# A kernel that waits for its routing scatters in groups, and moves four more of them behind the last unit's modulation

## The chip, the cores and the metric

The program runs on one core of a Trainium2 chip. The core has five engines with an instruction stream each: PE (matrix products), DVE and ACT (element-wise work), POOL (GpSimd: here element-wise work, and the DMAs whose addresses come from a tile) and SP (issues plain DMAs). They meet through semaphores: an instruction can wait until a semaphore has reached a count, and add to one when it is done; a DMA adds 16 to its semaphore when it has landed. The metric is the device time of one execution in microseconds (us), as the median of several runs.

## What is computed

The reference is one block of a network with adaptive layer norm on x of 8 x 1024 x 512: modulated layer norm, causal attention with 16 heads, a gated residual, a second modulated layer norm, and a feed-forward layer with one shared expert and 32 routed ones. The routing is what matters here:

```python
topk_idx, topk_w = route_tokens(scores, bias_corr)      # 4 experts per token
e_flat = topk_idx.reshape(-1)
oh = jax.nn.one_hot(e_flat, E, dtype=jnp.int32)
pos = jnp.take_along_axis(jnp.cumsum(oh, axis=0) - 1, e_flat[:, None], axis=1)[:, 0]
tok = jnp.repeat(jnp.arange(T), K)
valid = pos < CAP                                        # CAP = 256 per expert
xe = jnp.zeros((E, CAP, D), flat.dtype).at[e_flat, pos].set(flat[tok], mode='drop')
h = relu2(jnp.einsum('ecd,ehd->ech', xe, up_w))
ye = jnp.einsum('ech,edh->ecd', h, down_w)
...
routed = gathered.reshape(T, K, D).sum(axis=1).reshape(B, S, D)
shared = relu2(hidden_states @ shared_up_w.T) @ shared_down_w.T
return routed + shared
```

A token's place in its expert's list is a running count over all tokens before it, so the lists are complete only when the last token has been routed.

## The kernel before

The program runs in four stages: q, k and v of all tokens; attention; a stage per token (output projection, gated residual, second norm, routing, shared expert), called the unit stage here; and the routed experts, one after the other. The unit stage goes over 16 units of 512 tokens, two to a batch (`half` 0 and 1). Its loop is unrolled, each engine runs through its own list in the order in which the code writes it, and waits are semaphores; there is no scheduler.

What POOL does in the body of unit u, in this order: `modulate` of unit u + 1 (six element-wise operations on three of four tiles of `ffn_h`, lines 1880 and 1882, once DVE has normalised them on line 2051; PE turns the result for the next unit on line 2265, and SP stores it to `h_rows`); `normalise` of unit u + 2 (twelve operations on `ffn_o`, lines 1899 to 1904); and `scatter` of unit u. The scatter waits for `slot_done` (DVE's line 2156, which ends the choice of experts), and then issues 16 indirect DMAs on line 1928, one for each of the 4 tiles x 4 choices; each writes 128 pairs (token, weight) from `ffn_info` to the places in `slot_info` that `ffn_slot` names, and adds 16 to `scattered[half]` when landed. Places past an expert's capacity are out of bounds and dropped. Nothing on POOL waits for a scatter's landing. SP does: at the head of the body of unit u it waits until the scatters of unit u - 2 have landed (line 1813, `scattered[half]`), and then frees the tiles of that half; and at the end (line 1855) for all of them, before it loads `slot_info` back into `exp_info` (line 1856). From `exp_info` DVE reads the token lists (line 390 on), POOL gathers the first rows of `exp_xg` (line 384), and the experts begin. Each expert's result is added to `out` by two indirect DMAs (line 1489), of which each expert's wait for the expert's before.

The last two units are written in another order. `BEFORE_LAST` is 14. In unit 13 only the first `FILLED_EARLY` = 16 - `HELD_BACK` = 12 scatters are issued; the other four follow in the body of unit 14, behind the modulation of unit 15 (whose fourth tile POOL does too there, lines 1888 and 1890) and ahead of unit 14's own 16. Unit 15 has no unit behind it: its 16 scatters are the last thing POOL does in this stage. SP loads the first four experts' weights (lines 361 and 364, eight loads of 512 KB) in the body of unit 15, ahead of its last wait.

Of the kernel before, what the change touches and what calls it, by code (L numbers as in the profile page):

```python
# [23 lines left out]
UT = UNIT // P  # L24
HALVES = S // UNIT
NE, NGR, EPG = 32, 8, 4
TOPG, TOPK = 4, 4
# [1613 lines left out]
def project_programs(nc, x, o_dram, inv_dram, mod_dram, woT, bo, gateT, bias, upT, downT, h2_dram, info_dram, out, late, bridge, relay, e_upT, e_downT):  # L1641
# [6 lines left out]
    with ExitStack() as ctx:  # L1648
# [59 lines left out]
        consts, pool_own, mark = late.consts, late.pool_own, late.mark  # L1708
# [9 lines left out]
        h2_out, x_out, scattered = late.h2_out, late.x_out, late.scattered  # L1718
# [5 lines left out]
        SCATTERED_AHEAD = TOPK  # L1724
        CHOSEN_AHEAD, PLACED_AHEAD = {0: (2,), 1: (3,), 2: (4, 5)}, 4
        BEFORE_LAST = UNITS - 2
        PROJECTED_AT, HELD_BACK = 2, 4
        AT_ONCE = (PROJECTED_AT - 1, PROJECTED_AT, PROJECTED_AT + 1)
        FILLED_EARLY = UT * TOPK - HELD_BACK
        DOWN_AT = {0: 0, 1: 1, 3: 2, 4: 3}  # L1730
# [130 lines left out]
        def gpsimd(pool):  # L1861
# [47 lines left out]
            def body(b, half, more):  # L1909
                u = b * HALVES + half  # L1910
                if more:
                    modulate(*((b, 1) if half == 0 else (b + 1, 0)))
                if half == 0 and not (isinstance(b, int) and b == LAST) or half == 1 and more:
                    normalise(u + 2)
                if u == BEFORE_LAST:
                    modulate_last_tile()
                    scatter(u - 1, 1 - half, FILLED_EARLY, UT * TOPK)
                scatter(u, half, 0, FILLED_EARLY if u == BEFORE_LAST - 1 else UT * TOPK)
                if not more:
                    pool.wait_ge(up_done, CREDIT + UP * UNITS)  # L1920
                    pool.iota(relay.iota_i[:, :], pattern=[[1, NK]], base=0, channel_multiplier=0).then_inc(relay.iota_done, 1)

            def scatter(u, half, first, end):

                pool.wait_ge(slot_done, CREDIT + u + 1)
                pool.sem_inc(mark, 1)
                for j in range(first, end):
                    pool.indirect_dma_start(  # L1928
                        info_dram[:, :], bass.IndirectOffsetOnAxis(slot[half][:, j:j + 1].bitcast(U32), 0),
                        info[half][:, j, :], None, bounds_check=SLOTS - 1, oob_is_err=False).then_inc(scattered[half], 16)  # L1930
# [449 lines left out]
def build(nc, x, cT, wmod, wqkvT, bqk, bv, woT, bo, gateT, bias, sh_upT, sh_downT, e_upT, e_downT, out):  # L2380
    mod_dram = nc.dram_tensor("mod_rows", [NB + 1, 6, D], FP32, kind="Internal").ap()
    qk_dram = nc.dram_tensor("qk_parts", [4, NB * NG, P, S], FP32, kind="Internal").ap()
    v_dram = nc.dram_tensor("v_rows", [NB * NG, S, P], FP32, kind="Internal").ap()
    o_dram = nc.dram_tensor("o_parts", [NB * NG, P, S], FP32, kind="Internal").ap()
    inv_dram = nc.dram_tensor("inverse_totals", [NB * NG, S // UNIT, GH, UNIT], FP32, kind="Internal").ap()
    h2_dram = nc.dram_tensor("h2_rows", [T + CAP, D], FP32, kind="Internal").ap()
    info_dram = nc.dram_tensor("slot_info", [SLOTS, 2], FP32, kind="Internal").ap()
    with ExitStack() as ctx:
        relay = Relay(nc, ctx)
        late = Late(nc, ctx)  # L2390
        bridge = Bridge(nc, late, ctx)
        project = project_programs(nc, x, o_dram, inv_dram, mod_dram, woT, bo, gateT, bias, sh_upT, sh_downT, h2_dram, info_dram, out, late, bridge, relay, e_upT, e_downT)
        bridge.place(nc, ctx)

        def attention_of(before):
            return attention_programs(nc, x, qk_dram, v_dram, o_dram, inv_dram, mod_dram, woT, bo, gateT, sh_upT, bridge, before)

        run_stages(nc, x, cT, wmod, wqkvT, bqk, bv, mod_dram, qk_dram, v_dram, h2_dram, info_dram, out, bridge, attention_of, project)
# [32 lines left out]
```

## Time and profile before

| what | us |
|---|---|
| median of three runs | 2986.56 (2967.17 to 2988.97) |
| the profiled execution | 3004.07 |
| its span, first to last instruction | 3002.1 |
| unit stage, first to last scatter | 1778.67 to 2694.15 |
| experts, from the first gather to the end | 2698.51 to 3002.1 |

The profile is one execution, some 17 us above the median of the runs. Its page gives busy time by engine, the chain of work that ended last, the costliest groups of instructions and the DMA queues; other views are the timeline of one engine, who waited for whom, busy time by windows, and DMA packets by queue in a window. Queue q0 is POOL's (scatters, gathers, adds), q1 is SP's. In a timeline row the idle time of the engine ahead of an instruction stands in brackets, with what ended it. On POOL the time of an indirect DMA's row is that of issuing it, not of its landing. Times of a PE matmul's end are modelled.

### The profile page before, as it was taken

How to read it: one execution, taken by the hardware profiler on the slowest of the kernel's cores; microseconds unless marked ns; L12 is line 12 of the kernel's file. 1: busy time of each engine (PE TensorE's matmuls, PEld its weight loads, DVE VectorE, ACT ScalarE, POOL GpSimd, SP SyncE). 2: the span in 40 equal slices, each digit the busy share in tenths (PEclk: the TensorE clock that was granted, in tenths of full speed). 3: DMA queues.
4: the chain of work that ended last, by engine and by line, in shares of the span. 5: the costliest groups of instructions: out<-in, count | busy, mean ns of one | idle time of the engine just before them, and what ended most of it. 6: DMA issues, size and time to landing. Idle time of an engine off the chain costs nothing. (4 is left out here: it accounts for less than half of the span.)

```text
span 3002.1 us, 49807 instructions
## 1 busy us (share of the span) xinstructions
PE 2888.5 (96%) x16480; PEld 2162.3 (72%) x16480; DVE 2177.5 (73%) x5342; ACT 1343.4 (45%) x2436; POOL 1841.3 (61%) x1079
## 2 busy tenths in 40 slices
PE   8999999999999999999999989999999999989996
PEld 5788888766666666666666677777777788768785
DVE  6555555688788878877888587877778777856774
ACT  2222222166666666666666532233322233226774
POOL 1333222277888788888887255766656666655664
PEclk9999999999999999999999999999999999999998
DMA  7555555756655665556555433232232322228996
GB/s 254 200 195 197 189 182 182 231 121 139 139 121 116 137 136 127 116 132 138 131 115 135 129 96 102 95 102 85 82 102 82 111 90 81 88 77 241 241 246 120
DMA packets 281948, 420.53 MB, mean 140 GB/s; under 512 B 48463, under 2 KB 132687, under 8 KB 281742
## 3 DMA queue, kind: packets, MB, share of 16 engines
q1 hardware_dynamic: 259214, 384.22, 45.2%
q0 software_dynamic: 22528, 33.72, 5.9%
q8 instruction: 109, 1.79, 0.3%
q14 instruction: 97, 0.79, 0.1%
HBM read 263.38 MB, written 153.01 MB: 139 GB/s over the span
## 5 line engine op out<-in xcount | busy, mean ns | idle before, releaser
L247 DVE CUSTOM_DVE_ANT_0 att_ps_s<-att_ps_s,att_causal 128x512 f32<-128x512 f32 (+1 forms) x992 | 469.0, 502 | 173.6 <-PE att_ps_s L1304 169.7
L1166 ACT ACTIVATE att_pt<-att_ps_p 128x512 f32<-128x512 f32 (+1 forms) x1024 | 524.2, 588 | 140.2 <-PE att_ps_p L1389 107.1
L1304 PE MATMUL att_ps_s<-att_ks,att_qs 96*128 96x512 f32 x1488 | 511.7, 371 | 2.2 <-DVE att_lower L253 0.6
L1386 PE MATMUL att_ps_p<-att_qs,att_ks 98*128 98x512 f32 (+3 forms) x1536 | 495.8, 363 | 8.6 <-ACT att_pt L1166 7.8
L1098 POOL TENSOR_TENSOR att_pt<-att_pt 128x1024 f32<-128x1024 f32 (+2 forms) x153 | 331.2, 2164 | 161.1 <-PE att_ps_o L1330 139.5
L1105 POOL TENSOR_TENSOR att_gathered<-att_gathered,att_pt 128x2048 f32<-128x2048 f32 (+1 forms) x92 | 388.1, 4219 | 7.2
L1928 POOL DMA_INDIRECT slot_info<-ffn_info,ffn_slot x256 | 279.6, 1092 | 115.5 <-issue 76.5
L253 DVE TENSOR_REDUCE att_lower<-att_ps_s 128x1 f32<-128x512 f32 x496 | 338.9, 683 | 5.2 <-PE att_ps_s L1304 5.2
L1386 PEld LDWEIGHTS att_ps_p<-att_qs,att_ks 98*128 98x128 f32 x1536 | 270.7, 190 | 81.0 <-issue 34.3
L1304 PEld LDWEIGHTS att_ps_s<-att_ks,att_qs 96*128 96x128 f32 x1488 | 273.3, 189 | 75.0 <-DVE att_rowmax L247 28.5
L577 POOL TENSOR_TENSOR qkv_x<-qkv_x,qkv_mod 128x512 f32<-128x512 f32 x60 | 83.6, 1393 | 368.4 <-DVE qkv_x L671 368.4
L1330 PE MATMUL att_ps_o<-att_pt,att_vs 128*32 128x512 f32 (+3 forms) x3072 | 267.6, 489 | 0.0
L2245 PE MATMUL ffn_ps_m<-ffn_dn_hi,ffn_a_hi 128*128 128x512 f32 x512 | 208.0, 406 | 4.0 <-DVE ffn_att L145 2.5
L1880 POOL TENSOR_TENSOR ffn_h<-ffn_h,ffn_mod 128x512 f32<-128x512 f32 x45 | 70.2, 1560 | 227.8 <-DVE ffn_h L2051 227.8
L1330 PEld LDWEIGHTS att_ps_o<-att_pt,att_vs 128*32 128x32 f32 x3072 | 90.1, 109 | 157.8 <-issue 117.0
L2245 PE MATMUL ffn_ps_m<-ffn_hT_hi,ffn_up_hi_first 128*128 128x512 f32 x512 | 202.9, 396 | 0.0
L2245 PE MATMUL ffn_ps_m<-ffn_dn_hi,ffn_a_lo 128*128 128x512 f32 x512 | 201.7, 394 | 0.0
L840 PE MATMUL qkv_ps_m<-qkv_hT_hi,qkv_w_hi 128*128 128x512 f32 x512 | 200.0, 391 | 1.4 <-DVE qkv_hT_lo L676 1.4
L2245 PE MATMUL ffn_ps_m<-ffn_dn_lo,ffn_a_hi 128*128 128x512 f32 x512 | 201.4, 393 | 0.0
L2245 PE MATMUL ffn_ps_m<-ffn_hT_hi,ffn_up_lo_first 128*128 128x512 f32 x512 | 200.7, 392 | 0.0
L2245 PE MATMUL ffn_ps_m<-ffn_hT_lo,ffn_up_hi_first 128*128 128x512 f32 x512 | 200.7, 392 | 0.0
L840 PE MATMUL qkv_ps_m<-qkv_hT_hi,qkv_w_lo 128*128 128x512 f32 x512 | 199.4, 389 | 0.0
(313 smaller groups left out, 6725.6 us busy)
## 6 DMA issues: line engine op xcount, KB each, us to landing
att_qs<-qk_parts SPq DMA_DIRECT2D x96, 512.0 KB, 6.8
att_ks<-qk_parts SPq DMA_DIRECT2D x96, 512.0 KB, 12.7
qk_parts<-qkv_out_hi SPq DMA_DIRECT2D x128, 256.0 KB, 2.2
qk_parts<-qkv_out_lo SPq DMA_DIRECT2D x128, 256.0 KB, 2.4
qkv_x<-x SPq DMA_DIRECT2D x16, 1024.0 KB, 5.5
v_rows<-qkv_out_v SPq DMA_DIRECT2D x64, 256.0 KB, 2.3
att_vs<-v_rows SPq DMA_DIRECT2D x32, 512.0 KB, 16.2
o_parts<-att_o SPq DMA_DIRECT2D x64, 256.0 KB, 7.7
```

The lines of the kernel that those rows point to most:

```text
L247: dve.tensor_tensor_reduce(part, part, self.causal[:, UNIT - (c1 - c0):UNIT], scale=1.0, scalar=MASKED, op0=ALU.add, op1=ALU.max, accum_ou ...
L253: dve.reduce_max(under[:, low:low + 1], part, axis=AX.X).then_inc(self.max_done, 1)
L577: pool.tensor_tensor(xt, xt, mod[:, 1, :], ALU.mult).then_inc(mul_done, 1)
L840: last = pe.matmul(ps_m[n % BANKS][:, :], w_part[:, k, (n % NG) * P:(n % NG + 1) * P], h_part[:, k, :], start=k == 0 and a + c == 0, stop= ...
L1098: pool.tensor_tensor(into, into, tile(c)[:, :, col:UNIT], ALU.add).then_inc(add_done, 1)
L1105: pool.tensor_tensor(into, into, tile(c)[:, :, col:UNIT], ALU.add).then_inc(add_done, 1)
L1166: act.activation(tile(c)[:, h, col:UNIT], ps_p[(NPROB * prev.g + n) % NP][:, col:UNIT], ACT.Exp, scale=float(HD) ** -0.5).then_inc(exp_don ...
L1304: pe.matmul(bank("s", cur.g, i)[:, 0:c1 - c0], qs[cur.slot][0:STACK, h, t * P:(t + 1) * P], ks[cur.slot][0:STACK, h, c0:c1], start=True, s ...
L1330: last = pe.matmul(ps_o[h * HD:(h + 1) * HD, col:UNIT], vs[group.slot][:, kt, h * HD:(h + 1) * HD], tile(c)[:, h, col:UNIT], start=kt == 0 ...
L1386: last = pe.matmul(part[:, i * (UNIT - col):(i + 1) * (UNIT - col)], ks[prev.slot][:, h + i, kt * P:(kt + 1) * P], qs[prev.slot][:, h + i, ...
L1928: pool.indirect_dma_start(info_dram[:, :], bass.IndirectOffsetOnAxis(slot[half][:, j:j + 1].bitcast(U32), 0), info[half][:, j, :], None, b ...
L2245: last = pe.matmul(bank, a[m], c[n], start=i + j == 0, stop=i + 1 == len(pairs) and j == 2)
```

## The change

Two things are changed. `HELD_BACK` goes from 4 to 8, so that unit 13 issues 8 scatters in its own body and 8 in that of unit 14. And `scatter` waits, ahead of every fourth of a unit's scatters but the first (ahead of the ninth alone in units 14 and 15), until all the unit's scatters before it have landed. The wait is on POOL.

```diff
-        PROJECTED_AT, HELD_BACK = 2, 4
+        PROJECTED_AT, HELD_BACK = 2, 8
         AT_ONCE = (PROJECTED_AT - 1, PROJECTED_AT, PROJECTED_AT + 1)
         FILLED_EARLY = UT * TOPK - HELD_BACK
...
                 pool.wait_ge(slot_done, CREDIT + u + 1)
                 pool.sem_inc(mark, 1)
+                at_once = 4 if u < BEFORE_LAST else 8
                 for j in range(first, end):
+                    if j and j % at_once == 0:
+                        pool.wait_ge(scattered[half], 16 * (UT * TOPK * (u // HALVES) + j))
+                        pool.sem_inc(mark, 1)
                     pool.indirect_dma_start(
                         info_dram[:, :], bass.IndirectOffsetOnAxis(slot[half][:, j:j + 1].bitcast(U32), 0),
                         info[half][:, j, :], None, bounds_check=SLOTS - 1, oob_is_err=False).then_inc(scattered[half], 16)
```

POOL's list at a unit of the first thirteen (here unit 12, `half` 0), from the scatters to the first operation of the next modulation; names are tiles, the bracket is the semaphore waited for. Before:

```order
L1928 DMA slot_info<-ffn_info0,ffn_slot0 8192x2 [waits ffn_slot]
L1928 DMA slot_info<-ffn_info0,ffn_slot0 8192x2 x15
L1880 TENSOR_TENSOR ffn_h2<-ffn_h2,ffn_mod 128x512 [waits ffn_norm]
L1882 TENSOR_TENSOR ffn_h2<-ffn_h2,ffn_mod 128x512 [waits ffn_mul]
```

and now (four lines were added above, so line 1928 is 1932):

```order
L1932 DMA slot_info<-ffn_info0,ffn_slot0 8192x2 [waits ffn_slot]
L1932 DMA slot_info<-ffn_info0,ffn_slot0 8192x2 x3
L1932 DMA slot_info<-ffn_info0,ffn_slot0 8192x2 [waits ffn_scattered0]
L1932 DMA slot_info<-ffn_info0,ffn_slot0 8192x2 x3
L1932 DMA slot_info<-ffn_info0,ffn_slot0 8192x2 [waits ffn_scattered0]
L1932 DMA slot_info<-ffn_info0,ffn_slot0 8192x2 x3
L1932 DMA slot_info<-ffn_info0,ffn_slot0 8192x2 [waits ffn_scattered0]
L1932 DMA slot_info<-ffn_info0,ffn_slot0 8192x2 x3
L1880 TENSOR_TENSOR ffn_h2<-ffn_h2,ffn_mod 128x512 [waits ffn_norm]
L1882 TENSOR_TENSOR ffn_h2<-ffn_h2,ffn_mod 128x512 [waits ffn_mul]
```

The 16 scatters and what stands behind them keep their places; three of the 16 now wait for landings. POOL's list from the end of the last modulation (line 1890) to the end of the stage: the scatters that unit 13 (tiles 1) held back, those of unit 14 (tiles 0) and of unit 15 (tiles 1). Before:

```order
L1890 TENSOR_TENSOR ffn_h2<-ffn_h2,ffn_mod 128x512 [waits ffn_dve_own]
L1928 DMA slot_info<-ffn_info1,ffn_slot1 8192x2 [waits ffn_slot]
L1928 DMA slot_info<-ffn_info1,ffn_slot1 8192x2 x3
L1928 DMA slot_info<-ffn_info0,ffn_slot0 8192x2 [waits ffn_slot]
L1928 DMA slot_info<-ffn_info0,ffn_slot0 8192x2 x15
L1928 DMA slot_info<-ffn_info1,ffn_slot1 8192x2 [waits ffn_slot]
L1928 DMA slot_info<-ffn_info1,ffn_slot1 8192x2 x15
L1921 IOTA exp_iota_i 128x9 [waits ffn_up]
```

and now:

```order
L1890 TENSOR_TENSOR ffn_h2<-ffn_h2,ffn_mod 128x512 [waits ffn_dve_own]
L1932 DMA slot_info<-ffn_info1,ffn_slot1 8192x2 [waits ffn_slot,ffn_scattered1]
L1932 DMA slot_info<-ffn_info1,ffn_slot1 8192x2 x3
L1932 DMA slot_info<-ffn_info1,ffn_slot1 8192x2 [waits ffn_scattered1]
L1932 DMA slot_info<-ffn_info1,ffn_slot1 8192x2 x3
L1932 DMA slot_info<-ffn_info0,ffn_slot0 8192x2 [waits ffn_slot]
L1932 DMA slot_info<-ffn_info0,ffn_slot0 8192x2 x7
L1932 DMA slot_info<-ffn_info0,ffn_slot0 8192x2 [waits ffn_scattered0]
L1932 DMA slot_info<-ffn_info0,ffn_slot0 8192x2 x7
L1932 DMA slot_info<-ffn_info1,ffn_slot1 8192x2 [waits ffn_slot]
L1932 DMA slot_info<-ffn_info1,ffn_slot1 8192x2 x7
L1932 DMA slot_info<-ffn_info1,ffn_slot1 8192x2 [waits ffn_scattered1]
```

Eight of unit 13's scatters stand behind the modulation in place of four, and units 14 and 15 have one wait each, ahead of their ninth. No other engine's list is changed.

## Rows read from the trace of the kernel before

**Rows 1.** The page: span, and shares of the chain that ended last, by engine.
```profile
span 3002.1 us, 49807 instructions
...
DMA 6%; issue 3%; POOL 1%; PE 0%; ACT 0%; POOLq 0%; DVE 0%; DVEq 0%; ACTq 0%
```
**Rows 2.** Chain that ended last, in order of time: start us, us, what.
```profile
2692.85 1.30 POOL slot_info L1928
...
2725.08 7.15 DMA out<-exp_y,exp_tok_add
...
2733.24 0.31 POOL out L1489
```
**Rows 3.** Windows: length, busy of PE, PEld, DVE, ACT, POOL, PEclk, DMA share, GB/s.
```profile
2652.20:2655.80 3.60, 3.60 (x18) 2.98 (x17) 3.21 (x12) 0.65 (x2) 2.76 (x3) 1.00 1.09 339
...
2663.80:2668.00 4.20, 3.79 (x13) 3.00 (x13) 1.45 (x3) 3.27 (x6) 0.00 (x0) 0.50 0.02 4
...
2465.00:2525.00 60.00, 59.20 (x283) 47.91 (x282) 48.10 (x102) 19.23 (x34) 40.68 (x34) 1.00 0.34 105
```
**Rows 4.** Who waited for whom, 1770 to 2720 us: total us, times, longest.
```profile
PE ffn_ps_t L2265 <- POOL ffn_h L1882: 17.6, 9, 3.9
...
POOL ffn_h L1880 <- DVE ffn_h L2051: 195.1, 14, 18.5
```
**Rows 5.** Timeline of POOL, unit 11: start us, us, instruction, idle ahead.
```profile
2465.17 1.03 POOL L1928 DMA_INDIRECT slot_info<-ffn_info,ffn_slot  x1 [1.22 <-DVE ffn_slot L2156]
...
2486.44 0.97 POOL L1928 DMA_INDIRECT slot_info<-ffn_info,ffn_slot  x1 [0.30 <-issue]
2499.95 1.51 POOL L1880 TENSOR_TENSOR ffn_h<-ffn_h,ffn_mod 128x512 f32<-128x512 f32 x1 [12.54 <-DVE ffn_h L2051]
```
**Rows 6.** DMA packets of POOL's queue between 2694.70 and 2695.00 us: packets, MB, share.
```profile
q0 software_dynamic: 32, 0.00, 8.0%
```
**Rows 7.** Timeline of DVE, units 11 to 15: start us, us, instruction.
```profile
2492.22 0.69 DVE L147 TENSOR_TENSOR ffn_att<-ffn_att,ffn_mod 128x512 f32<-128x512 f32 x1
...
2598.36 0.69 DVE L147 TENSOR_TENSOR ffn_att<-ffn_att,ffn_mod 128x512 f32<-128x512 f32 x1
...
2670.51 0.18 DVE L2156 SCALAR_TENSOR_TENSOR ffn_slot<-ffn_place,ffn_over 128x16 int32<-128x16 f32 x1
```
**Rows 8.** Timeline of POOL, units 13 to 15: start us, us, instruction, idle ahead.
```profile
2598.15 0.97 POOL L1928 DMA_INDIRECT slot_info<-ffn_info,ffn_slot  x1 [0.31 <-issue]
...
2609.08 1.52 POOL L1880 TENSOR_TENSOR ffn_h<-ffn_h,ffn_mod 128x512 f32<-128x512 f32 x1 [4.42 <-DVE ffn_h L2051]
...
2621.22 1.52 POOL L1928 DMA_INDIRECT slot_info<-ffn_info,ffn_slot  x1 [0.16 <-issue]
...
2625.59 0.98 POOL L1928 DMA_INDIRECT slot_info<-ffn_info,ffn_slot  x1 [0.30 <-issue]
2639.29 1.34 POOL L1928 DMA_INDIRECT slot_info<-ffn_info,ffn_slot  x1 [12.73 <-DVE ffn_slot L2156]
...
2650.24 0.97 POOL L1928 DMA_INDIRECT slot_info<-ffn_info,ffn_slot  x1 [0.30 <-issue]
2651.51 0.97 POOL L1928 DMA_INDIRECT slot_info<-ffn_info,ffn_slot  x1 [0.30 <-issue]
...
2661.47 0.97 POOL L1928 DMA_INDIRECT slot_info<-ffn_info,ffn_slot  x1 [0.30 <-issue]
2671.54 0.99 POOL L1928 DMA_INDIRECT slot_info<-ffn_info,ffn_slot  x1 [9.10 <-DVE ffn_slot L2156]
...
2683.51 0.97 POOL L1928 DMA_INDIRECT slot_info<-ffn_info,ffn_slot  x1 [0.30 <-issue]
```
**Rows 9.** DMA packets by queue between 2465 and 2471.3 us, POOL's.
```profile
q0 software_dynamic: 128, 0.00, 1.5%
```
**Rows 10.** DMA packets by queue between 2639 and 2655.8 us, SP's queue and POOL's.
```profile
q1 hardware_dynamic: 2138, 2.65, 53.8%
q0 software_dynamic: 256, 0.00, 1.1%
```

## The prediction

> **What bounds the kernel now.** I read the page first: a span of 3002.1 us, in a profiled execution of 3004.07, and a chain that ended last of which DMA, issue and POOL are nearly all that is named [rows 1]. So PE's high busy share is not the whole story, and I asked where that chain runs. In order of time it starts with unit 15's last scatters on POOL, goes through the reload of the list and the first gathers to the first expert, and then from add to add: a landing of 7.15 us, then POOL's next add [rows 2]. The adds wait for each other, so whatever delays the first expert delays the end by as much. Up to the last unit it is different. There PE is busy 59.20 of 60.00 us in a unit [rows 3], and what it waits for from POOL is the modulation, 17.6 us in nine waits [rows 4]; POOL in turn waits 195.1 us in 14 pieces for DVE's normalised rows ahead of that modulation. A POOL that is later by less than one of those pieces delays nobody. So three things are to be found out: what a wait costs POOL, how much room it has in each unit, and what a later end of unit 15's scatters costs.
>
> **What one wait costs.** The change adds 43 waits that hold: three in each of units 0 to 12 (39), one in the first half of unit 13's scatters, one in its second half, one each in units 14 and 15. A 44th, ahead of unit 13's ninth scatter, finds landings some 20 us old. Today scatters follow each other with 0.30 us between the end of one and the start of the next [rows 5]. With a wait, that gap becomes the landing of the last one, and POOL's waking. The landing: the last scatter's issue ends at 2692.85 + 1.30 = 2694.15 [rows 2], and its 32 packets lie between 2694.70 and 2695.00 [rows 6], so it lands 0.55 to 0.85 us after its end. The waking: DVE's slots are ready at 2670.51 + 0.18 = 2670.69 [rows 7], the scatter that waits for them starts at 2671.54 [rows 8], 0.85 later; an add waits for a DMA that landed at 2725.08 + 7.15 = 2732.23 and starts at 2733.24 [rows 2], 1.01 later. So a wait costs 0.55 + 0.85 - 0.30 = 1.10 us at least and 0.85 + 1.01 - 0.30 = 1.56 at most; I take 1.4. It cannot be nothing, since the wait is reached ahead of the landing.
>
> The nearest rule is about that landing. The Trainium skill, page "DMA: Bandwidth & Descriptors", section "Anatomy of one DMA — SWDGE (gpsimd) path", gives a DMA of this kind a fixed time of about 2.0 us, most of it the write's receipt, longest when the target is HBM. With its 2.0 us for the landing, as an estimate, a wait would cost 2.0 + 0.85 - 0.30 = 2.6 us, and the sum below would be 2.6 instead of 1.4. The trace's 0.85 at most speaks against that when the DMA queues are quiet.
>
> **Units 0 to 12.** Three waits are 4.2 us (3.3 to 4.7). Behind them on POOL stand the modulation and, after it, the normalisation that PE's projection needs. In unit 11 POOL idles 12.54 us between its last scatter and the modulation, waiting for DVE [rows 5]; that is the shortest such piece in the thirteen units. 8 us stay, so the cost is nothing. The landings there may be slower while SP's load still runs, but in unit 11 four scatters' 128 packets are through by 2471.3 beside it [rows 9]. The later scatters now lie beside DVE's gated residual. In unit 13 they do so already: the scatter at 2598.15 runs beside DVE's multiply at 2598.36, which takes 0.69, as the one at 2492.22 does with no scatter beside it [rows 7, 8]. So DVE loses nothing there that a row shows.
>
> **Unit 13.** The first half is now eight scatters and one wait. The eighth ended at 2598.15 + 0.97 = 2599.12 [rows 8]; with 1.4 that is 2600.5, 8.5 us ahead of the modulation at 2609.08, where today 4.42 are left. The second half starts at 2621.22 as before. Four scatters ended at 2625.59 + 0.98 = 2626.57; four more at 1.28 (0.97 and the gap of 0.30) and one wait are 5.1 + 1.4, so it ends at 2633.1. Unit 14's slots let the next scatter start at 2639.29, after 12.73 us of idleness [rows 8]. 6 us stay: nothing.
>
> **Unit 14.** Its wait falls where SP loads 4 MB of expert weights. DMA queues are full in that stretch (share 1.09 from 2652.20 on, 0.02 after 2663.80) [rows 3], and landings are slow: eight scatters' 256 packets have gone by 2655.8 beside 2138 of SP's [rows 10], though the eighth ended at 2650.24 + 0.97 = 2651.21 [rows 8]. So the ninth starts no later than 2655.8 + 1.01 = 2656.8 instead of 2651.51. The last eight took from 2651.51 to 2661.47 + 0.97, 10.93 us, so they end at 2667.7. Unit 15's scatters start at 2671.54, when the slots are there. Of 9.10 us of idleness 3.8 stay: nothing, but it is the narrowest place.
>
> **Unit 15.** Here is no cover. The ninth scatter comes at 2683.51, 0.30 after the eighth's end; with a wait it comes 1.4 later, and so do the last landing, the reload, the gathers and the first expert. Nothing else becomes late in its place.
>
> **The sum** is 0 + 0 + 0 + 1.4 us: 3004.07 would become 3005.5, and on the median of the runs 2986.56 + 1.4 = **2988.0 us**. I see no term on the other side: holding back four more scatters takes them from a place where POOL had 4.42 us to spare already.
>
> **Rivals.**
> *The waits overrun in every unit (slower).* If landings in units 0 to 12 took as long as beside the weight loads, a wait would cost 5.3 us (2656.8 less 2651.51), three 15.9, which is 3.4 more than unit 11's 12.54. With some 3.4 us in 13 units PE would wait 44 us longer for the modulation, and the run would take 3032. It decides from 12.54 / 3 = 4.2 us for a wait on. For it speaks only that SP's loads reach into the scatters' first third; against it, the 128 packets that were through in time [rows 9]. 4 in 100.
> *Unit 14's wait overruns.* If its eighth scatter lands only when the loads are over, at 2663.8, the last eight run from 2664.8 to 2675.7, and unit 15's scatters start 2675.7 + 0.3 - 2671.54 = 4.5 us late: 1.4 + 4.5 is 2992.5. The loads' place beside the scatters could shift so. 10 in 100.
> *Scatters and loads stand in each other's way, and the wait parts them.* From 2652.20 to 2655.80 ACT is busy 0.65 of 3.60 us in the last unit's work [rows 3]; if the scatters among the loads are a cause, holding eight back could give up to the wait's own 5.3 us: 2986.56 + 1.4 - 5.3 = 2982.7. No row names the scatters as the cause, and their 256 packets are few beside 2138. 8 in 100.
> *The waits do nothing* (the landing is always there first): 2986.6. The 0.55 us at least between a scatter's end and its packets speaks against it. 5 in 100.
> *A gain of more than 1%* would need 30 us. All that PE idles in a unit is 0.80 us in unit 11's 60 [rows 3], 13 in 16 units, so the unit stage has not that much to give even if all of it were the scatters' doing. 3 in 100, for what I don't see.
>
> **How the numbers follow.** The forecast has 70 in 100. A measurement of this kernel can tell about 1%, 30 us, from no change. The forecast and the second to fourth rivals lie within it (93), the gain above it is faster (3), the overrun in every unit slower (4). The range: the cases within 1% lie between 2982.7 and 2992.5, but the three runs of one kernel lie between 2967.17 and 2988.97, and the profiled execution at 3004.07, so what a median can be is set by that spread: 2966 (the lowest run) to 3002 (the highest case and some 10 us of spread).
>
> **What would show it.** In the new profile: gaps of 1.4 to 1.9 us (0.30 + 1.10 to 1.56) between every fourth and fifth scatter in units 0 to 12, and POOL's idleness ahead of the modulation down by about 4 us, to 8 or more; PE's waits for the modulation as before; 5 us ahead of unit 14's ninth scatter; 1.7 us ahead of unit 15's ninth, and 1.4 us more from the first to the last of its scatters. I am wrong if POOL reaches a modulation after DVE, if unit 15's scatters start on POOL's account and not on that of the slots, or if the experts' part is shorter or longer by more than a few us.

## The result, and the profile after

The changed kernel took 2967.34 us (median of 22 runs) where the kernel before took 2982.46 beside it (22 runs): a ratio of 0.995, 95% interval 0.9936 to 0.9965, some 15 us less. The forecast was 1.4 us more. That 2967.34 still lies in the stated range (2966 to 3002) is luck: the range's lower end came from the spread of the runs, not from anything that would make the kernel faster. A later measurement of the same two gave 2967.11 against 2979.60, a ratio of 0.9967 (0.9953 to 0.9982).

The profiled execution of after took 2974.38 us, with a span of 2972.5. First its page: the span, and the chain that ended last by engine, to be held against [rows 1]. PE stands in it now with 2%, DMA with 5%.

```profile
span 2972.5 us, 49851 instructions
...
DMA 5%; issue 2%; PE 2%; POOL 1%; POOLq 0%; DVE 0%; DVEq 0%
```

Cut at ACT's first relu of unit 1, at that of unit 14, and at the first gather of the experts, the two traces compare so:

| stretch | before, us | after, us | difference |
|---|---|---|---|
| up to unit 1 | 1775.63 | 1782.28 | +6.65 |
| units 1 to 13 | 809.78 | 769.95 | -39.83 |
| units 14 and 15, to the first gather | 113.10 | 110.08 | -3.02 |
| experts | 303.59 | 310.19 | +6.60 |
| span | 3002.1 | 2972.5 | -29.6 |

The first and the last stretch differ as much between two traces of one kernel (a second trace of after has 1774.66 for the first, a second trace of before 312.0 for the last). What is left is units 1 to 13. The 39.83 us there are the difference of two single executions, though: the traced one of before took 3004.07 us, longer than any of its 22 runs (the longest took 2994.19), and that of after 2974.38, 7 us above its median. Between the medians the change is worth 15 us. The view by windows answers [rows 3], over all thirteen units (columns: us, busy time of PE, of PE's weight loads, DVE, ACT, POOL with the number of instructions, the granted clock, DMA share, GB/s). Before:

```profile
1775.63:2585.41 809.78, 779.85 (x3667) 627.97 (x3667) 627.81 (x1327) 252.78 (x444) 525.92 (x443) 0.99 0.30 93
```

After:

```profile
1782.28:2552.23 769.95, 769.95 (x3667) 625.95 (x3667) 628.46 (x1328) 252.01 (x444) 520.24 (x444) 1.00 0.31 98
```

After, PE is busy without a gap: each of the thirteen units takes 59.23 us. Before, they took 60.2 to 67.2 us; 29.93 us of them PE was idle, and its busy time is 9.90 us longer than after. The waits of after in this stretch answer [rows 4] (engine, line, what it waited for: us in total, times, longest). PE has no row at all.

```profile
POOL ffn_h L1880 <- DVE ffn_h L2055: 89.1, 13, 8.2
POOL slot_info L1932 <- DMA slot_info<-ffn_info,ffn_slot: 79.3, 39, 3.7
...
ACT ffn_relu L1985 <- PE ffn_ps_m L2249: 42.9, 40, 1.1
ACT ffn_relu L1985 <- DVE ffn_a_lo L2190: 42.4, 35, 2.1
```

POOL's timeline around a wait, and ahead of the modulation, in one unit of after answers [rows 5] (start, us, engine, line; in brackets the idle time ahead and what ended it):

```profile
2440.82 1.14 POOL L1932 DMA_INDIRECT slot_info<-ffn_info,ffn_slot  x1 [0.30 <-issue]
2443.93 0.97 POOL L1932 DMA_INDIRECT slot_info<-ffn_info,ffn_slot  x1 [1.98 <-DMA slot_info<-ffn_info,ffn_slot]
...
2462.15 0.97 POOL L1932 DMA_INDIRECT slot_info<-ffn_info,ffn_slot  x1 [0.30 <-issue]
2470.09 1.52 POOL L1880 TENSOR_TENSOR ffn_h<-ffn_h,ffn_mod 128x512 f32<-128x512 f32 x1 [6.96 <-DVE ffn_h L2055]
```

A wait costs 1.98 - 0.30 = 1.68 us, and 6.96 us stay ahead of the modulation. The last three units on POOL answer [rows 8]:

```profile
2565.53 1.19 POOL L1932 DMA_INDIRECT slot_info<-ffn_info,ffn_slot  x1 [0.30 <-issue]
2575.94 1.53 POOL L1880 TENSOR_TENSOR ffn_h<-ffn_h,ffn_mod 128x512 f32<-128x512 f32 x1 [9.22 <-DVE ffn_h L2055]
...
2599.22 1.03 POOL L1932 DMA_INDIRECT slot_info<-ffn_info,ffn_slot  x1 [0.30 <-issue]
2606.19 1.34 POOL L1932 DMA_INDIRECT slot_info<-ffn_info,ffn_slot  x1 [5.95 <-DVE ffn_slot L2160]
...
2624.00 0.97 POOL L1932 DMA_INDIRECT slot_info<-ffn_info,ffn_slot  x1 [5.92 <-DMA slot_info<-ffn_info,ffn_slot]
...
2634.37 0.97 POOL L1932 DMA_INDIRECT slot_info<-ffn_info,ffn_slot  x1 [0.30 <-issue]
...
2646.95 1.76 POOL L1932 DMA_INDIRECT slot_info<-ffn_info,ffn_slot  x1 [1.99 <-DMA slot_info<-ffn_info,ffn_slot]
...
2657.95 0.17 POOL L1921 IOTA exp_iota_i<- 128x9 int32 x1
2662.31 0.99 POOL L384 DMA_INDIRECT exp_xg<-h_rows,exp_tok_get  x1 [4.19 <-issue]
```

Unit 14's wait took 5.92 us, and unit 15's first scatter (2634.37) stands 0.30 behind unit 14's last one: it starts on POOL's account, where before 9.10 us were idle. The slots it needs were ready 4.85 us before: DVE's row, to be held against the last of [rows 7], is

```profile
2629.34 0.18 DVE L2160 SCALAR_TENSOR_TENSOR ffn_slot<-ffn_place,ffn_over 128x16 int32<-128x16 f32 x1
```

so that they came 77.3 us behind ACT's first relu of unit 14, and 85.3 in before.

So the waits cost about what was forecast, and something else gave back far more. The question for the runs was what.

### The profile page after: what moved, and what is told of

It reads as the page before. It is cut to its first block and busy times, and to the rows that moved or that the text cites. A ratio compares the mean times of both kernels' runs of the same rounds, so it can differ in the third digit from the quotient of the medians.

```text
span 2972.5 us, 49851 instructions
## 1 busy us (share of the span) xinstructions
PE 2886.9 (97%) x16480; PEld 2167.9 (73%) x16480; DVE 2182.2 (73%) x5342; ACT 1344.1 (45%) x2436; POOL 1841.0 (62%) x1079
## 5 line engine op out<-in xcount | busy, mean ns | idle before, releaser
L1932 POOL DMA_INDIRECT slot_info<-ffn_info,ffn_slot x256 | 270.0, 1055 | 177.9 <-DMA slot_info<-ffn_info,ffn_slot 91.2
L840 PE MATMUL qkv_ps_m<-qkv_hT_lo,qkv_w_hi 128*128 128x512 f32 x512 | 199.3, 389 | 0.0
```

The costliest lines, as they stand in the source:

```text
L840: last = pe.matmul(ps_m[n % BANKS][:, :], w_part[:, k, (n % NG) * P:(n % NG + 1) * P], h_part[:, k, :], start=k == 0 and a + c == 0, stop= ...
L1932: pool.indirect_dma_start(info_dram[:, :], bass.IndirectOffsetOnAxis(slot[half][:, j:j + 1].bitcast(U32), 0), info[half][:, j, :], None, b ...
```

## The experiments

Ten new kernels ran, and the kernel before and the changed kernel once more, in three groups of four; each group ran on one chip with runs of the kernel before beside it. The kernel before itself differed between groups: 2978.88 in the first, 3016.02 in the second (9 runs, 3006.61 to 3023.92), 2979.60 in the third. I put that down to the chip when I wrote the expectations of the third group; but the second and the third ran on the chip of the same number, so what made the second different is not known. All kernels together, with what one trace of each shows of units 1 to 13 (the time is the median of all runs, and beside the traces of before it is that of the runs of their group):

| kernel | units 1 to 13, us | of them at 59.2 to 59.3 | time, us | ratio to before beside it (95%) |
|---|---|---|---|---|
| before, first trace | 809.8 | 0 | 2982.46 | |
| before, second trace | 815.5 | 1 | 3016.02 | |
| after | 769.9 | 13 | 2967.34 | 0.995 (0.9936 to 0.9965) |
| after, second trace | 769.9 | 13 | 2967.11 | 0.9967 (0.9953 to 0.9982) |
| waits alone | 769.9 | 13 | 2970.32 | 0.9964 (0.9945 to 0.9982) |
| eight held back alone | 780.1 | 10 | 2984.66 | 1.003 (1.0007 to 1.0052) |
| increments for waits | 858.1 | 0 | 3053.21 | 1.0252 (1.0224 to 1.028) |
| row moved later | 816.6 | 0 | 3009.93 | 1.0106 (1.0077 to 1.0135) |
| POOL's own stop | 769.9 | 13 | 2967.65 | 0.9839 (0.981 to 0.9868) |
| waits by eights | 770.3 | 12 | 2970.54 | 0.9853 (0.983 to 0.9876) |
| eight scatters a unit | 784.5 | 7 | 2971.40 | 0.9862 (0.9835 to 0.989) |
| waits, none in the last two | 770.0 | 13 | 2968.69 | 0.9969 (0.9956 to 0.9983) |
| own stop, none in the last two | 769.9 | 13 | 2968.03 | 0.9963 (0.9946 to 0.9979) |
| longer row | 783.9 | 5 | 2981.87 | 1.0005 (0.9985 to 1.0024) |

### The waits without the other half of the change

```diff
-        PROJECTED_AT, HELD_BACK = 2, 8
+        PROJECTED_AT, HELD_BACK = 2, 4
```

> The waits as in the changed kernel, but only four of unit 13's scatters held back, as before. Theory A (a long unbroken row of scatters delays PE's up columns in every unit, and the waits break the row): units 1 to 13 take 59.23 us each as in the changed kernel's trace, the up columns come 2.72 us apart, and the time is within 4 us of the changed kernel's 2967. Rival C (the gain is that of holding back eight in the last two units): units take 60.2 to 62.9 us as before, and the time is that of the kernel before, 2982.

Measured 2970.32 us, and 59.23 us in every unit. The waits alone make the gain: 8.6 us beside the kernel before, and within 4 us of the changed kernel.

### The other half without the waits

The kernel before, with the same line changed from 4 to 8.

> Eight of unit 13's scatters held back, and no waits. Theory A, and rival B (not the length of the row counts, but which scatters fall on DVE's one-hot operations, 13.5 to 16.2 us behind the first up column): units take 60.2 to 62.9 us as before, the time is within 4 us of the kernel before, 2982. Rival C: about 2967 as the changed kernel.

Measured 2984.66 us, no gain (0.07 to 0.52% slower). Rival C falls. But the trace spoke against theory A, too: with rows of 16 unbroken scatters, ten of thirteen units took 59.23 us.

```profile
1776.02:2556.16 780.14, 773.77 (x3667) 626.80 (x3667) 632.12 (x1327) 251.91 (x443) 523.97 (x442) 1.00 0.31 97
```

The late units are units 1, 2 and 8 (66.70, 59.84 and 61.33 us). In units 2 and 8 no up column is late; there DVE waits 0.72 us, and 0.66 and 1.33, for tiles of PE's projection, for which it doesn't wait in unit 10, one of 59.23 us. So an unbroken row allows late units and doesn't force them; with the waits I saw none in any trace.

### Increments in place of the waits

```diff
                     if j and j % at_once == 0:
-                        pool.wait_ge(scattered[half], 16 * (UT * TOPK * (u // HALVES) + j))
-                        pool.sem_inc(mark, 1)
+                        for _ in range(18):
+                            pool.sem_inc(mark, 1)
```

> In each place of a wait POOL runs 18 semaphore increments instead (about 1.2 us by the 0.06 us at which such instructions follow each other), so that the scatters stand about where the changed kernel has them, but nothing waits for a landing. If the landing itself counts (A1): units take 60.2 to 62.9 us, time 2982. If only the gap in the row counts (A2), or only which scatters fall on DVE's one-hot operations (B): units take 59.23 us, time about 2967.

It didn't make the pause that was meant: the scatters still follow each other 0.30 us apart, since POOL's instruction front runs through the increments (0.08 us apart at the first stop) while earlier scatters are still being issued. So it tells nothing about landing against gap, and every theory missed it. What it did was worse than before, 3053.21 us. ACT in unit 4 shows where (relu and what it waited for; two of its eight relus):

```profile
1994.35 0.60 ACT L1985 ACTIVATE ffn_relu<-ffn_ps_m 128x512 f32<-128x512 f32 x1 [3.16 <-remote]
...
2004.35 0.60 ACT L1985 ACTIVATE ffn_relu<-ffn_ps_m 128x512 f32<-128x512 f32 x1 [8.37 <-remote]
```

Two up columns that PE makes 2.72 us apart are seen by ACT 10.00 us apart. "Remote" in this view is a semaphore for which the profile has no nearer releaser; here it is PE's `up_done`. PE itself was held, too. Its largest row of waits in units 1 to 13 names none: "issue" is time in which an engine waited for nothing that the profile shows.

```profile
PE ffn_ps_m L2249 <- issue: 24.5, 46, 1.7
```

### The row moved behind the next unit's choice of experts

```diff
                 pool.sem_inc(mark, 1)
+                if u < BEFORE_LAST - 1:
+                    pool.wait_ge(sel_done, CREDIT + u + 2)
+                    pool.sem_inc(mark, 1)
                 for j in range(first, end):
```

> The kernel before, with the 16 scatters of units 0 to 12 in one unbroken row that starts only when DVE has done the next unit's one-hot operations (some 13 us later). Theory A: the row is as long as before, so PE is still delayed in each unit by 1 to 4 us, at a later place; 2982 or more, also since the scatters now end less than 2 us ahead of the modulation. Rival B: nothing falls on the one-hot operations, the up columns come 2.72 us apart and units take 59.23 us, up to 1 us more where the modulation comes late: 2967 to 2980.

Measured 3009.93 us. No up column came late, as rival B has it, but the units took 59.6 to 65.9 us, as theory A has it: the lateness moved with the row. In unit 5 the row stood on POOL from

```profile
2037.17 1.42 POOL L1931 DMA_INDIRECT slot_info<-ffn_info,ffn_slot  x1 [18.15 <-DVE ffn_sel L2124]
...
2057.72 0.97 POOL L1931 DMA_INDIRECT slot_info<-ffn_info,ffn_slot  x1 [0.30 <-issue]
```

and DVE, which follows PE's projection tile by tile, got through three of its tiles without a wait and then stood still for the fourth:

```profile
2050.53 0.69 DVE L151 BATCH_NORM_STATS2 ffn_stats<-ffn_x 128x6 f32<-128x512 f32 x1
2053.15 0.69 DVE L145 TENSOR_TENSOR ffn_att<-ffn_ps_m,ffn_bo 128x512 f32<-128x512 f32 x1 [1.92 <-remote]
```

That is a signal of PE's that comes late, but it is not what the time went to. PE never waits for POOL or DVE in units 1 to 13 of this trace; its one row of waits, and one of the pauses in unit 5, are

```profile
PE ffn_ps_m L2248 <- issue: 25.9, 44, 1.5
```

```profile
2058.10 0.40 PE L2248 MATMUL ffn_ps_m<-ffn_dn_lo,ffn_a_hi 128*128 128x512 f32 x1 [0.81 <-issue]
```

So here PE itself stops between its matmuls about the end of the row. Of the 46.7 us that units 1 to 13 take more than in after, PE is idle in 26.4, and its busy time is 20.3 longer (790.26 us against 769.95).

Rival B (coincidence with the one-hot operations) falls with this and with the run of eight scatters below.

### POOL stops for work of its own, not for a landing

The second group took up what was learnt: A became theory D (POOL's instruction front must be stopped inside the row), against E (the landing counts).

```diff
+            stops = []
...
                     if j and j % at_once == 0:
-                        pool.wait_ge(scattered[half], 16 * (UT * TOPK * (u // HALVES) + j))
+                        stops.append(j)
+                        pool.iota(earlier_i[:, :, :], pattern=[[1, NGR], [-1, NGR]], base=0, channel_multiplier=0).then_inc(pool_own, 1)
+                        pool.wait_ge(pool_own, CREDIT + 4 + len(stops))
                         pool.sem_inc(mark, 1)
```

> The runs so far: with unbroken rows the up columns are late in some units and not in others; with the waits in none. In the trace POOL's instruction front (the small register moves) runs through the whole row some 10 us ahead of the scatters' issue, and at each wait it stands. Here POOL stops in each place of a wait for a small iota of its own (0.2 us), which is done as soon as the four scatters ahead of it are issued, not when they have landed. Theory D (it is the front that must be stopped, the landing doesn't matter): units 1 to 13 take 59.23 us, the up columns come 2.72 us apart, time 2964 to 2972. Rival E (it is the number of transfers under way, so the landing matters): some or all units take 60 to 63 us, time 2975 to 2985.

Measured 2967.65 us where the kernel before took 3016.02 beside it, and 59.23 us in all thirteen units. POOL's timeline at one stop:

```profile
1848.09 1.15 POOL L1936 DMA_INDIRECT slot_info<-ffn_info,ffn_slot  x1 [0.30 <-issue]
1849.23 0.24 POOL L1933 IOTA ffn_earlier_i<- 128x64 int32 x1
1850.32 0.99 POOL L1936 DMA_INDIRECT slot_info<-ffn_info,ffn_slot  x1 [0.85 <-issue]
```

The next scatter comes 1.08 us behind the last one's end, where the wait for a landing takes 1.98. In units 1 to 13 the landing doesn't matter, and E falls. D came out as expected, but it isn't shown against its nearest rival: a stop leaves a gap in the row as well (1.08 us in place of 0.30), and the run that was to make a gap without a stop made none.

### Waits by eights

```diff
-                at_once = 4 if u < BEFORE_LAST else 8
+                at_once = 8
```

> Waits by eights in all units, eight held back. Theories D and E alike say that rows of eight do nearly as well, since the late columns of before fall behind the ninth scatter: no late column, units of 59.23 us, time 2964 to 2970. If a row must be shorter than eight: some units of 60 to 63 us, time 2972 to 2982.

Measured 2970.54 us. Rows of eight do nearly as well, not quite: a late column shows in units 2, 8, 11 and 13 (a step of 3.47 to 5.13 us from the relu of column 4 to that of column 5, usually 2.7; columns are counted from 0), of which only unit 8 got longer, by 0.37 us. In the six traces with rows of four there is none.

### Eight scatters in place of sixteen

```diff
-        FILLED_EARLY = UT * TOPK - HELD_BACK
+        FILLED = 8
+        FILLED_EARLY = FILLED - HELD_BACK
```

with `FILLED` in place of `UT * TOPK` where scatters are issued or waited for.

> The kernel before with only the first eight of each unit's 16 scatters; half of the list is left unfilled (the experts then get fewer tokens, at the same size). Theories D and E: the row ends before the columns that came late, no late column, units of 59.23 us, and unit 15's scatters end 10 us earlier: 2982 less 15 and less 10, 2957. If the late columns don't come from the scatters: some or all units of 60 to 63 us, time 2972.

Measured 2971.40 us, 14 us above what D and E gave, and a miss for both. Time and units are those of the other case, but the scatters are the cause all the same: a row of eight with no stop in it does hold columns up, in every other unit (61.5 to 61.9 us in units 3, 5, 7, 9, 11 and 13), and where stops come every four, none is late. It is also the clearest sight of the mechanism. POOL's last scatter in unit 3, and what it does next:

```profile
1905.14 0.97 POOL L1929 DMA_INDIRECT slot_info<-ffn_info,ffn_slot  x1 [0.30 <-issue]
1933.14 1.52 POOL L1881 TENSOR_TENSOR ffn_h<-ffn_h,ffn_mod 128x512 f32<-128x512 f32 x1 [27.03 <-DVE ffn_h L2052]
```

ACT's relus of columns 3, 4 and 5 in the same unit:

```profile
1901.97 0.60 ACT L1982 ACTIVATE ffn_relu<-ffn_ps_m 128x512 f32<-128x512 f32 x1 [1.08 <-PE ffn_ps_m L2246]
...
1907.64 0.60 ACT L1982 ACTIVATE ffn_relu<-ffn_ps_m 128x512 f32<-128x512 f32 x1 [4.04 <-PE ffn_ps_m L2246]
...
1909.58 0.60 ACT L1982 ACTIVATE ffn_relu<-ffn_ps_m 128x512 f32<-128x512 f32 x1 [0.30 <-DVE ffn_a_lo L2187]
```

Column 4 is seen 1.53 us behind the last scatter's end (1905.14 + 0.97 = 1906.11), 2.95 us late. Column 5 is used 1.94 us behind it, and what that relu waited for is DVE, not PE. PE takes 2.72 us for a column, so column 5's product cannot have been delayed by what delayed column 4's: PE went on, and what came late is the signal. The semaphore records of this trace say it outright (some columns of other units have no record; unit 3 has all eight): `up_done` rises for columns 4 and 5 at 13.87 and 13.99 us from the first relu, 0.12 apart, and for columns 6 and 7 at 16.35 and 19.07, on time. By PE's own rows, whose ends are modelled, columns 4 and 5 were done at 10.90 and 13.62.

### The kernel before, once more

> The kernel before once more, for its trace alone. If late columns are the kernel's fixed state: all units from 1 to 13 take 60 to 63 us as in the first trace. If they come and go from one execution to the next (D and E): some units take 59.23 us with columns 2.72 us apart, and the time goes with the number of late units.

This trace (3018.73 us) has one unit of 59.23 us; the others take 60.2 to 67.9. So late units come and go from one execution to the next, and in this one nearly all were late. Its waits in units 1 to 13, beside those of after shown above (the rows on PE come from the same view of PE alone):

```profile
POOL ffn_h L1880 <- DVE ffn_h L2051: 197.6, 13, 21.5
...
ACT ffn_relu L1981 <- PE ffn_ps_m L2245: 52.4, 41, 4.4
...
ACT ffn_relu L1981 <- remote: 47.2, 16, 6.3
```

```profile
PE ffn_ps_t L2265 <- POOL ffn_h L1882: 17.8, 11, 3.8
PE ffn_ps_t L2265 <- DVE ffn_hT_lo L2014: 9.3, 8, 1.2
```

and ACT's relus of columns 4 to 7 in unit 2:

```profile
1847.06 0.60 ACT L1981 ACTIVATE ffn_relu<-ffn_ps_m 128x512 f32<-128x512 f32 x1 [1.08 <-DVE ffn_a_lo L2186]
...
1851.42 0.60 ACT L1981 ACTIVATE ffn_relu<-ffn_ps_m 128x512 f32<-128x512 f32 x1 [2.72 <-remote]
...
1853.70 0.60 ACT L1981 ACTIVATE ffn_relu<-ffn_ps_m 128x512 f32<-128x512 f32 x1 [0.64 <-PE ffn_ps_m L2245]
...
1858.04 0.60 ACT L1981 ACTIVATE ffn_relu<-ffn_ps_m 128x512 f32<-128x512 f32 x1 [2.70 <-remote]
```

where after has, column 4 to 5 in unit 2:

```profile
1852.44 0.60 ACT L1985 ACTIVATE ffn_relu<-ffn_ps_m 128x512 f32<-128x512 f32 x1 [1.08 <-PE ffn_ps_m L2249]
...
1855.16 0.60 ACT L1985 ACTIVATE ffn_relu<-ffn_ps_m 128x512 f32<-128x512 f32 x1 [1.08 <-PE ffn_ps_m L2249]
```

The last column of that unit of the kernel before is seen 21.92 us behind its first, in after 19.37. From there the delay goes its way: DVE can split the last columns only then, starts its gated residual later (there it waits another 1.42 us for a tile of PE's projection, a second late signal), normalises later, POOL modulates later, and PE, which by then is on time with its own work, waits to turn the rows.

### The changed kernel, and three more, on one chip

The third group put the changed kernel beside two that leave the last two units without stops, and one that asks what POOL's front does while signals are held.

> The changed kernel once more, on one chip with the next three. The runs so far show that the kernel before depends on the chip (2979 on one, 3016 on another), and kernels whose POOL stops every four or eight scatters do not (2968 to 2971). So 2964 to 2971 whatever the chip, and units of 59.23 us in the trace; if the changed kernel shared the dependence, it would move with the kernel before.

> Waits by fours in units 0 to 13 alone, none in the last two, and four held back as before. By the trace of the changed kernel unit 14's wait and the later held-back ones end on the path (unit 15's scatters start 0.30 us behind unit 14's), which cost unit 15 some 3 to 4 us, and its own wait 1.7 us: 3 to 6 us less than the changed kernel run beside it. If rows of 16 in the last two units hold PE's signals there (the up columns of unit 15 are late in every kernel so far), nothing is gained or some us lost.

```diff
-        PROJECTED_AT, HELD_BACK = 2, 8
+        PROJECTED_AT, HELD_BACK = 2, 4
...
-                at_once = 4 if u < BEFORE_LAST else 8
+                at_once = 4 if u < BEFORE_LAST else 16
```

> As the run before, with POOL's stop for its own small iota in place of the wait for a landing (1.09 us between scatters in place of 1.98, as measured). Units 0 to 13 have room for either, so the same time as that run within 2 us; 3 to 6 us less than the changed kernel if its last two units' waits cost what its trace shows.

The same two lines changed in the kernel with POOL's own stop.

Measured 2967.11, 2968.69 and 2968.03 us: no difference. The 3 to 6 us expected from leaving out the last two units' waits are not there, and neither version beats the changed kernel. From the first relu of unit 14 to the first gather the three take 113.8, 112.2 and 112.4 us, the kernel before 113.1 in its first trace, the changed kernel 110.1 in its first: this stretch moves by some us between two traces of one kernel, so what eight held back, and waits in the last two units, are worth is below what these runs can tell.

The traces do show why the 3 to 6 us are not there. Where POOL waits for a landing ahead of unit 14's ninth scatter (both traces of after, waits alone, waits by eights), unit 15's slots are ready 77.3 to 77.6 us behind the first relu of unit 14; where unit 14's 16 scatters run unbroken (seven traces), 84.8 to 87.0 us. So the wait doesn't hold unit 15 up: its scatters start at 81.9 to 83.4 us with it and at 85.7 to 87.9 without. Here POOL's own stop does not do the same (85.0), while the run with increments, which waits for no landing, has 77.9; why is open.

The fourth kernel of this group, against the kernel before:

```diff
                 pool.sem_inc(mark, 1)
+                if 0 < u < BEFORE_LAST - 1:
+                    pool.wait_ge(pool_own, CREDIT + 4 + 24 * u)
                 for j in range(first, end):
...
                         info[half][:, j, :], None, bounds_check=SLOTS - 1, oob_is_err=False).then_inc(scattered[half], 16)
+                if u < BEFORE_LAST - 1:
+                    for n in range(24):
+                        pool.iota(earlier_i[:, n % NGR, n // NGR:n // NGR + 1], pattern=[[0, 1]], base=0, channel_multiplier=0).then_inc(pool_own, 1)
```

> The kernel before with 24 tiny iotas on POOL behind the 16 scatters of units 0 to 12, without a wait between (3 to 4 us of POOL, of 12 idle). POOL's front then stands at a full queue for most of the row, and reaches its next wait (for DVE's rows) only when most scatters are issued. If PE's signals are held while POOL's front stands at a wait with scatters queued behind it (H-wait): no late columns, units of 59.23 us, 2968. If they are held by the queued scatters themselves (H-queue): late columns as before, the time of the kernel before on this chip, within 10 us.

Measured 2981.87 us, the time of the kernel before. Late columns show in units 1, 3 and 8 of its trace; units 2 and 4 to 7 take 59.8 to 59.9 us with no late column (in unit 5 DVE waits 0.75 us for a tile of PE's projection). The added wait, for the iotas of the unit before, stands ahead of a row and not in it. That the signals are held because POOL's front stands at a wait is not borne out; that the queued scatters do it is not shown by this either, since the trace doesn't show where the front stood, and the 24 iotas took 1.9 us, not 3 to 4.

## Why the prediction was wrong, and where it was right

**What a wait costs: right in kind, a little low.** The gap was forecast at 1.4 to 1.9 us and is 1.96 to 2.01 in nearly all units; the wait costs 1.68 us, not 1.10 to 1.56. The landing was read rightly: in after the packets of a fourth scatter are over 0.76 to 0.80 us behind its end, within the 0.55 to 0.85 of [rows 6]. From there to POOL's next scatter it takes 1.2 us, more than the 0.85 and 1.01 that I read from two other waits.

The Trainium skill's fixed time of about 2.0 us (page "DMA: Bandwidth & Descriptors", section "Anatomy of one DMA — SWDGE (gpsimd) path"), read as counting from the end of POOL's row, gave 2.6 as an estimate. The measured 1.68 lies nearer to the trace's bounds than to that.

**Units 0 to 13: the cover was there.** 6.96 us stay ahead of the modulation in most units (4.93 in unit 7), not 8 or more, because the 12.54 of [rows 5] was itself the mark of a late unit: DVE's rows come earlier once nothing is late, and without waits 11.7 us are idle in the units of 59.23 us of the kernel with eight held back alone. 11.7 less three times 1.68 is 6.7. Unit 13 is as forecast: 9.22 us stay ahead of the modulation (8.5 forecast), 5.95 ahead of unit 14 (6 forecast).

**Units 14 and 15: small, and different from the forecast.** Unit 14's wait took 5.92 us (5.3 forecast), but the 3.8 us behind it were gone, since unit 15's slots came 8.0 us earlier than before, which I had not foreseen; this was named as the narrowest place, and that unit 15's scatters start on POOL's account was named as a sign of being wrong. Unit 15's wait cost 1.99 - 0.30 = 1.69, and its row 23.58 us instead of 22.61. The 1.4 us on the path are real on POOL and lost in what this stretch varies by.

**The sum: the missing term.** "I see no term on the other side" is the sentence that failed: the sum puts at nothing what the scatters cost the other engines, and that was worth 15 us between the medians. The sentence rests on a step in the last rival: "All that PE idles in a unit is 0.80 us in unit 11's 60 [rows 3], 13 in 16 units, so the unit stage has not that much to give". One window of one unit stood for thirteen. The window happened to lie on one of the two shortest periods of that trace (60.22 and 60.25 us); six of the thirteen are 62.9 to 63.1 us long, one 67.2, and over all thirteen PE is idle 29.93 us. Had the window been cut over the stage, the 30 us asked for would have been there to see, in an execution some 17 us above the median of the runs. PE's waits for the modulation, which I expected "as before", were part of it: 17.6 us before, none after.

**The question that was not asked.** I read from [rows 4] that PE waits 17.6 us for POOL's modulation and POOL 195.1 us for DVE, and took from it that POOL has room. Both are true. But PE, waiting behind POOL, behind DVE, is one chain, and it is a chain with a cause: why is DVE late, when it is busy 627.81 of 809.78 us? The next step back is ACT's relu, which in the same stretch of the kernel before waits 55.3 us in 27 pieces for a signal of PE, put down to "remote". I had passed over this row (the same row stood in the waits of the whole kernel, with 65.1 us in 29 pieces):

```profile
ACT ffn_relu L1981 <- remote: 55.3, 27, 4.1
```

A PE that by its own rows is never late, and an ACT that waits for it, don't go together; that contradiction was the lead. Part of it lies in how the rows are made: the ends of matmuls are modelled, and a late signal leaves no mark on PE's rows, only on those of the engine that waits.

**The rivals.** The nearest was "scatters and loads stand in each other's way, and the wait parts them", at 8 in 100: its idea, that the scatters cost others something, was right, and at its place, the last two units, something is gained too (unit 15's slots come some 8 us earlier), but not enough to show in the time. The main place is another: what the runs show is that rows of scatters, not transfers of SP, are what delays in units 1 to 13 (a stop that doesn't wait for any transfer cures it). Stops are worth 15.1 us in the measurement of the result, 8.6 in the first group (2970.32 against 2978.88), 10.9 to 12.5 in the third (2968.69 to 2967.11 against 2979.60), and 45.5 to 48.4 in the second (2970.54 and 2967.65 against 3016.02).

**What stays open.** Shown: the lateness belongs to unbroken rows of these DMAs (it moves with the row, is gone with stops by four, nearly gone by eight, and remains with rows of eight that end in no stop); in unit 3 of the run with eight scatters, where all records are there, it is PE's signal that comes late, not its product; and in units 1 to 13 no landing need be waited for. But signals are not all that is held: in two runs PE itself stops for 25.9 and 24.5 us in all. Not shown: whether POOL's front must stand, or whether a gap in the row is enough; what in the chip holds the signals, and PE; and why with the same instructions some units are late and others not, and more of them in one group than in another. The last run tried one answer and got no support for it.

## What to carry to other kernels

A wait on an engine that has room can be worth more than it costs: a long row of DMAs from POOL, issued without a stop, can hold up what other engines signal to each other, and a stop every four cured that here. Read a stage's idle time over the whole stage, never from one period, above all where periods alternate. And where an engine waits for another that by its own rows is never late, follow that contradiction before calling the stage full.

## What the runs showed of the hardware that was not expected

- While POOL issues a row of indirect DMAs, signals of PE to ACT and DVE can come late, by some 1 to 3 us in most late units (2.95 in unit 3 of the run with eight scatters), and in the run with added increments ACT waited 8.37 us for one. In the run with eight scatters two held signals come together, 0.12 us apart, about 1.5 us behind the end of the last scatter's issue.
- PE's matmuls can be held as well: with the row moved later PE stopped 44 times, 25.9 us in all, for nothing that the profile shows.
- Semaphore increments between POOL's DMAs do not pace them: 18 of them left the gap at 0.30 us, and 54 a unit cost 74 us in all (3053.21 against 2978.88).
- A stop inside the row that waits for POOL's own small operation costs 1.08 - 0.30 = 0.78 us, less than half of a wait for a landing (1.68), and does the same.
- PE's granted clock in units 1 to 13 is 0.99 on average before and 1.00 after. In before it stood at 0.50 (1.2 GHz in place of 2.4) in three stretches of 3.41 us; each lies in or just behind a pause in which PE waited 2.04 to 3.94 us for POOL's modulation. After has no such pause and no such stretch.
